# Attention products with values issued in two halves, one after each score step

**Trace summary.** One profiled execution on the slowest core, in us unless ns is written; L12 is line 12 of the kernel. 1 busy time (PEld: TensorE's weight loads), 2 busy tenths in 40 slices (PEclk: granted clock), 3 DMA queues, 4 the chain that ended last, 5 costly groups with the idle time before them and its releaser, 6 DMA issues.

```text
span 676.5 us, 8080 instructions; the slowest of 8 cores (663.1 to 676.5 us)
## 1 busy us (share of the span) xinstructions
PE 480.6 (71%) x3060; PEld 227.6 (34%) x3060; DVE 390.7 (58%) x785; ACT 237.1 (35%) x362; POOL 108.1 (16%) x196
## 2 busy tenths in 40 slices
PE   2924767658752388898897699999745658777774
PEld 2512333355331243332332364444322213333332
DVE  5797564653543378766740345555694566878513
ACT  3511323210030144644655422222124024666572
POOL 1021111110102042211211100000040203422320
PEclk9955678769875589977976979999976556989797
DMA  8300004707048400000000515000028910000000
GB/s 232 87 1 0 0 0 91 237 4 126 0 127 193 55 2 4 2 1 2 2 2 1 194 52 174 0 0 0 17 71 223 156 17 2 2 1 3 1 2 8
DMA packets 26189, 35.34 MB, mean 52 GB/s; under 512 B 5134, under 2 KB 19158, under 8 KB 25870
## 3 DMA queue, kind: packets, MB, share of 16 engines
q1 hardware_dynamic: 23078, 34.67, 21.2%
q0 software_dynamic: 3072, 0.16, 0.3%
HBM read 27.39 MB, written 7.27 MB: 51 GB/s over the span
## 4 chain that ended last, share of the span: by engine, by line
PE 46%; DVE 21%; ACT 11%; issue 9%; DMA 6%; POOL 4%; SPq 2%; ACTq 0%; POOLq 0%; DVEq 0%
PE ps L652 9%; ACT work L1049 7%; DVE mcol L1227 5%; PE ps L898 4%; PE ps L889 4%; PE ps L900 4%; PE ps L636 3%; PE ps L611 3%; PE ps L663 2%; DMA qs<-mpart 2%; DVE stats L1288 2%; DVE xn L1299 2%; DMA kd<-work 2%; POOL qs L484 2%; DMA work<-gates 1%
## 5 line engine op out<-in xcount | busy, mean ns | idle before, releaser
L1227 DVE TENSOR_REDUCE mcol<-ps 128x2 f32<-128x1024 f32 (+3 forms) x160 | 165.8, 1062 | 84.1 <-PE ps L595 47.6
L1049 ACT ACTIVATE work<-ps 128x1024 f32<-128x1024 f32 (+3 forms) x160 | 136.7, 897 | 137.2 <-PE ps L636 83.4
L611 PE MATMUL ps<-ks,qs 48*128 48x512 bf16 (+4 forms) x320 | 65.5, 417 | 36.0 <-ACT work L1049 21.8
L652 PE MATMUL ps<-work 128*32 128x256 f32 (+3 forms) x896 | 87.8, 495 | 1.7 <-ACT work L1049 1.4
L636 PE MATMUL ps<-qs,ks 51*128 51x256 bf16 (+2 forms) x448 | 62.5, 336 | 34.7 <-DMA qs<-mpart 24.1
L1701 POOL TENSOR_TENSOR rstd<-var,mhalf 128x4 f32<-128x4 f32 (+1 forms) x21 | 21.7, 1035 | 273.3 <-DVE var L1294 229.7
L636 PEld LDWEIGHTS ps<-qs,ks 51*128 51x128 bf16 (+1 forms) x448 | 19.5, 100 | 96.6 <-issue 31.4
L484 POOL DMA_DIRECT2D qs<-mpart x96 | 49.9, 527 | 4.7 <-POOL mpart L477 4.7
L692 PE MATMUL ps<-ident,xn 128*128 128x128 f32 x72 | 19.6, 425 | 30.8 <-DVE xn L1299 30.2
L471 POOL CAST mpart<-mturned 16x128 bf16<-16x128 f32 (+1 forms) x16 | 4.5, 281 | 230.7 <-ACT mturned L1038 230.7
L1567 DVE TENSOR_TENSOR work<-work,ps 128x512 f32<-128x512 f32 x32 | 21.9, 685 | 32.6 <-PE ps L900 29.4
(11 more groups left out here) (257 smaller groups left out, 650.6 us busy)
## 6 DMA issues: line engine op xcount, KB each, us to landing
work<-gates SPq DMA_DIRECT2D x22, 256.0 KB, 6.3
work<-in_vpad SPq DMA_DIRECT2D x2, 2048.0 KB, 13.7
w<-in_w SPq DMA_DIRECT2D x1, 3072.0 KB, 24.7
kd<-work SPq DMA_DIRECT2D x6, 384.0 KB, 3.3
ks<-kd SPq DMA_DIRECT2D x4, 576.0 KB, 14.1
kd<-work SPq DMA_DIRECT2D x6, 256.0 KB, 3.5
work<-in_wmod SPq DMA_DIRECT2D x1, 1152.0 KB
work<-in_rope SPq DMA_DIRECT2D x1, 1024.0 KB, 5.0
```

What stands on the lines that cost most here:

```text
L611: last = pe.matmul(ps[:, 2 * a.buffer[use] + half, 0:keys], q_stack(a, qt // a.otiles)[rows, at, qt % a.otiles * P:(qt % a.otiles + 1) * P ...
L652: last = pe.matmul(ps[row:row + STRIP, AV_BANK, f:a.qwidth], v[:, unit // a.maps, kt + j, sl], pslots[:, k % PSLOTS, sl % HALVES, j * a.qw ...
L1049: act.activation(pslots[:, k % PSLOTS, :, f:CH], ps[:, buffer:buffer + 2, f:CH], ACT.Exp).then_inc(s(n + "_exp"), 1)
L1227: dve.tensor_reduce(columns[:, i % 2, :, duo, qt % a.otiles, pc], ps[:, buffer:buffer + 2, 0:keys], AX.X, ALU.max).then_inc(s(n + "_mx"), 1)
```

**Starting point.**

- time, median of 3 runs: 679.76 us (677.31 to 695.54)
- profiled execution: 678.29 us, span of its slowest core 676.5 us
- cores of that execution: 663.1 to 676.5 us, mean granted clock 0.802 to 0.820
- PE busy: 480.6 us, 71% of the span
- DVE busy: 390.7 us, 58%
- ACT busy: 237.1 us, 35%
- L652, products with values: 87.8 us busy, 896 instructions
- L1049, exponentials: 136.7 us busy; idle before them 137.2 us
- L1227, row maxima: 165.8 us busy; idle before them 84.1 us

**Reference program.**

```python
# layer 2: masked attention, 16 heads of 8, with a bias by distance
scores = jnp.einsum('bhqd,bhkd->bhqk', q, k) * scale
scores = scores + alibi_bias(H, L)[None]          # -inf for later keys
attn = jax.nn.softmax(scores, axis=-1)
ctx = jnp.einsum('bhqk,bhkd->bhqd', attn, v)
...
# layer 3: unmasked attention, two maps of 16 heads, values of width 16
probs = jax.nn.softmax(attn1, axis=-1) - lam * jax.nn.softmax(attn2, axis=-1)
out = jnp.einsum('bhij,bhjd->bhid', probs, v)
```

**Patch.** The products of a block with the values are issued as two halves. The first follows the score step that the whole followed before; the second follows the next score step. In A3 a half is one key tile; in A2, where a block has one key tile, it is one half of the query columns, if at least 256 columns are left of the diagonal's start, otherwise the first half holds everything. The semaphore that counts finished blocks rises after the last matmul that a block has. The copy of a finished set and its turn come one step later.

```diff
--- before.py
+++ after.py
@@ -121,8 +121,21 @@
 
     def weighted_at(self, k):
 
-        b, odd = divmod(k - 3, DUOS)
-        return b if odd == 0 and 0 <= b < len(self.blocks) else None
+        b, half = divmod(k - 3, DUOS)
+        return (b, half) if 0 <= b < len(self.blocks) else None
+
+    def ended_at(self, k):
+
+        b, half = self.weighted_at(k) or (None, 0)
+        return self.ends.index(b) if half == DUOS - 1 and b in self.ends else None
+
+    def halves(self, b):
+
+        f = self.blocks[b][-1]
+        if self.kpb > 1:
+            return [[(j, 0, self.qwidth)] for j in range(self.kpb)]
+        middle = (f + self.qwidth) // 2 if self.qwidth - f >= 2 * P else self.qwidth
+        return [[(0, f, middle)], [(0, middle, self.qwidth)] if middle < self.qwidth else []]
 
     def after(self, what):
 
@@ -154,7 +167,7 @@
             if m == self.last_piece[0]:
                 before.append(("max", 0))
         beside, turned = [], 1
-        for k in range(self.nsteps + 5):
+        for k in range(self.nsteps + 6):
             items = []
             if k < self.nsteps:
 
@@ -163,9 +176,8 @@
                     items.append(("max", turned))
                     turned += 1
                 items += [("piece", m) for m in range(self.pieces_by(k - 1), self.pieces_by(k))]
-            b = self.weighted_at(k - 2)
-            if b in self.ends:
-                items.append(("out", self.ends.index(b)))
+            if self.ended_at(k - 2) is not None:
+                items.append(("out", self.ended_at(k - 2)))
             beside.append(items)
         self.rows_before, self.rows_beside = before, beside
 
@@ -640,19 +652,22 @@
                     last = both_masked(a.buffer[use], f, 0)
                 last.then_inc(s(n + "_sc"), 1)
 
-            def weighted(b):
+            def weighted(b, half):
 
                 i, unit, qc, kt, f = a.blocks[b]
-                pe.wait_ge(s(n + "_exp"), DUOS * (b + 1))
-                if b in a.starts and i:
-                    pe.wait_ge(s(n + "_ocopy"), i)
-                for j in range(a.kpb):
+                if half == 0:
+                    pe.wait_ge(s(n + "_exp"), DUOS * (b + 1))
+                    if b in a.starts and i:
+                        pe.wait_ge(s(n + "_ocopy"), i)
+                last = None
+                for j, lo, hi in a.halves(b)[half]:
                     for sl in range(SLOTS):
                         row, k = STRIP * sl, DUOS * b + sl // HALVES
-                        last = pe.matmul(ps[row:row + STRIP, AV_BANK, f:a.qwidth], v[:, unit // a.maps, kt + j, sl],
-                                         pslots[:, k % PSLOTS, sl % HALVES, j * a.qwidth + f:(j + 1) * a.qwidth],
-                                         start=(kt == 0 and j == 0), stop=(b in a.ends and j == a.kpb - 1), skip_group_check=True)
-                last.then_inc(s(n + "_pv"), 1)
+                        last = pe.matmul(ps[row:row + STRIP, AV_BANK, lo:hi], v[:, unit // a.maps, kt + j, sl],
+                                         pslots[:, k % PSLOTS, sl % HALVES, j * a.qwidth + lo:j * a.qwidth + hi],
+                                         start=(kt == 0 and half == 0), stop=(b in a.ends and j == a.kpb - 1), skip_group_check=True)
+                if last and not any(a.halves(b)[half + 1:]):
+                    last.then_inc(s(n + "_pv"), 1)
 
             def turn_out(j):
 
@@ -677,9 +692,8 @@
                     scores(k)
                 for kind, x in items:
                     row_work[kind](x)
-                b = a.weighted_at(k)
-                if b is not None:
-                    weighted(b)
+                if a.weighted_at(k):
+                    weighted(*a.weighted_at(k))
 
         @block.tensor
         def _(pe):
@@ -1051,8 +1065,8 @@
                 for kind, i in a.rows_beside[k]:
                     if kind == "max":
                         copy_max(i)
-                if a.weighted_at(k) in a.ends:
-                    copy_out(a.ends.index(a.weighted_at(k)))
+                if a.ended_at(k) is not None:
+                    copy_out(a.ended_at(k))
 
         @block.scalar
         def _(act):
```

**Outcome.** The edit saved 3.0% of the run time.

The changed kernel took 657.31 us, the median of four runs (657.0 to 660.1). The ratio to the kernel before is 0.9703, 95% interval 0.9665 to 0.9741: about 20 us less (0.0297 x 679). In some runs of the kernel before, cores were granted a lower clock and it took up to 695.54 us; the ratios in this document compare only runs without this.

A forecast was written before the change was run, and what follows sets the result against it. The prediction took a loop of waits to bound the unmasked attention and a nearly full TensorE to limit the masked one. It summed 679 - 6 (unmasked) - 4 (masked) + 1 (output copy) = 670 us, range 661 to 680.

The forecast's parts named there:

- the output copy of a set: Both attention stages: the only other thing to move, one step later with a step of slack left; charged 1 us.
- The loop: Unmasked attention: waits repeat every 2.89 us per block; halving the group holds 0.50 instead of 1.00; 6 us taken.
- The next limit: Unmasked attention: two row maxima per block on VectorE, 2.58 us, so a block falls from 2.89 to at least 2.58.
- TensorE has little room there: Masked attention: TensorE busy 18.08 or 16.95 of 20 us, idle some 20 us of 140; 4 us gain taken.
- The way to the other side: Masked attention: doubled weight loads and split matmuls cost 7 us, sinking clock loses the loop's gain of 10; ends at 685 us.
- Within 2%: Whole kernel: time stays within 2% of before, chance 0.68.
- faster by over 2%: Whole kernel: time falls by more than 2%, chance 0.25.

**Why the prediction was right in its direction and short in its size.**

**The main cause stood nowhere in the sum, and it gave about 15 us.** The forecast said that nothing else moves except the output copy of a set, one step later, and charged 1 us for it. That step failed. The change also moves the turn of a finished set by TensorE one step later. With that alone, whole groups left where they were, the kernel took 664.55 us, ratio 0.9780 (interval 0.9721 to 0.9839), against 0.9703 (0.9665 to 0.9741) for the whole change. The two stages with the changed code became 12.9 us shorter by it, and 15.3 by the whole change. With the copy alone moved, the ratio was 1.0025. VectorE's reading of the turned copy moved with the turn and was not taken apart from it.

The turn worked differently in the two stages.
- Masked: the turn (1.0 us at the full clock, 1.6 to 1.9 at the lower) stood directly ahead of the next set's whole group with values (1.0, or 1.9), so that at one such place TensorE issued no scores for 3.4 us, ScalarE stood still for 3.56 us, and TensorE then waited for it in turn: idle 3.1 us of 14. With turn and copy one step later, and so a score product ahead of the turn and one behind it, TensorE was idle 1.5 us of 13 at the same place. With only the turn moved the stage took 136.4 us instead of 140.9. With turn and copy moved and whole groups it took 134.3; with the group moved too, so that turn and group met in one step again, it was back at 141.6. The granted clock is not the cause: at the same median clock of 0.90 the stage took 138.9 us with only the copy moved and 134.3 with copy and turn moved.
- Unmasked: the turn shares a PSUM bank with the turned maxima of the coming set and waited for ScalarE to copy those out, 5.6 us in six waits on every core. One step later the wait is 0.5 us, the stage takes 98.6 us instead of 107.0, and a set of four blocks 11.65 instead of 12.97. This wait is not all of it: with group, copy and turn all one step later the wait was 0.7 us too, but turn and group met in one step, and a set took 12.42 us. The Trainium skill says in Perfetto Trace Analysis, Optimizing Tensor Performance, that independent groups of matmuls should rotate through different PSUM banks, so that the evacuation of one overlaps the matmuls of the next. The 5.6 us agree: two unrelated turns in one bank cost TensorE the wait for ScalarE. No run gave them separate banks.

**The loop was read rightly, but its gain is smaller than forecast, once the turn is in place.** The forecast took the loop of exponential, maxima product, group with values and score product (2.89 us per block) as what bounds the unmasked stage, and expected 6 us from halving the group. The trace shows the halved group in the loop, 0.57 where 1.00 stood, and the loop at 2.47 us where the forecast had about 2.4. But with whole groups and only the turn moved a set of four blocks already took 11.65 us (the stage 98.6), and in the changed kernel it takes 11.51 (the stage 99.3 us in an execution in which the granted clock fell within it, and 96.6 in one of another kernel with the same instructions there, in which it did not). Against kernels in which copy and turn both moved and the group stayed whole in time (11.90 and 11.91 us a set, 102.3 and 104.3 the stage), the halves give 0.4 us a set, about 3 us over the stage. They thus pay for the copy, which moves because it must follow the second half: with whole groups and the turn moved, moving the copy as well lengthened a set from 11.65 to 11.90 us. That it does so by standing close ahead of the copy of the maxima in ScalarE's order is a reading of the chain of waits, which passes through it, and no run shows it by itself.

**The next limit was named wrongly.** The forecast put it at the two row maxima of a block on VectorE, 2.58 us. What binds is the way of the maxima to the next set: copy by ScalarE, split and six issues by GpSimd, the transfer (0.41 + 1.51 us after the issues seen on the chain), then the first scores. A set of four blocks takes 11.43 us by it on the slowest core. The pure loop with whole groups takes 11.65, so halving the group could win only 0.2 us per set over moving the turn alone. VectorE, the limit that was named, is not far behind: it is busy 10.10 of these 11.43 us. The limit is read from the chain; no run moved the maxima earlier. In DMA: Bandwidth & Descriptors, Anatomy of one DMA, the Trainium skill fits about 2.0 us plus size for one transfer issued by GpSimd; the profile shows a median of 1.6 us from issue to landing for these of 1 KB, somewhat less, and the measured time is what counts here.

**The masked stage: 4 us forecast, 7.6 measured, and not by halves.** The forecast said that TensorE has little room there. In the whole stage TensorE was busy about 119 of 141 us before and 119 of 133 after, so the room of some 20 us was there and was partly used. Halves by columns account for about 1 us of it (134.3 with whole groups, 133.3 with halves, copy and turn one step later in both), which is within the scatter of the cores.

**The way to the other side did not open.** It was that doubled weight loads would cost 0.15 us in each of some 45 masked blocks and that the clock would sink. Only 40 of the 48 masked blocks are split (320 more instructions, eight a block). The split products issued back to back gave a masked stage of 133.7 us, no worse than whole ones at 134.3. The median granted clock of the masked stage was 0.88 before and about 0.91 after, with the gaps of TensorE shorter.

**The number.** 670 us was forecast with 661 to 680; the median of 657.31 lies below that range. Applied to the 679 us from which the forecast started, the ratio gives 659. "Within 2%" had the chance 0.68 and "faster by over 2%" 0.25; the gain was 3.0%. The sum of -6, -4 and +1 should have had a term of -15 for the turn, and about -5 for halves and copy together (0.9780 to 0.9703; the intervals of these two ratios overlap a little, so this last size is uncertain). That the direction came out right owes most to a cause that the forecast did not have.

**What to carry to other kernels.**

When a change shifts a schedule by a step, list everything that shifts with it, also the work that only comes at the ends of sets, and look at what each piece stands next to on its engine and which buffer it shares. A rare item directly ahead of the longest group costs its full length, because two long pieces without a product for the other engines between them let those run dry, and then TensorE waits for them. Before a loop is shortened, ask what the longer path around it takes: here the way of the maxima to the next set left 0.2 us of room under a loop that was shortened by far more.

**What was not expected of the hardware.**

- Splitting a group of four matmuls on 32-column strips in two by columns, weight loads and all, had no price that the stage shows, though the busy time of all products with values rose from 87.8 to 96.9 us. In the masked stage itself the busy time of these products rose from 45.5 to 52.7 us, and the stage took 134.3 us with whole groups and 133.7 with split ones issued back to back.
- The granted clock rose, not fell, as TensorE's gaps closed: from 290 to 310 us it was 0.85 with TensorE busy 17.59 us before, and 1.00 with 18.11 us after. The two windows hold different moments of the work, so this shows only that more busy time did not lower it here. The window before:

```profile
290.00:310.00 20.00, 17.59 (x177) 5.73 (x173) 13.35 (x15) 10.43 (x14) 4.50 (x10) 0.85 0.01 2
```
